# A graph layer's spread rows as bytes and 16-bit words, the byte row loaded in two halves

**Profiler page.** How to read it: one execution, slowest core, us unless ns; L and a number is a source line. 1 busy time by engine, 2 the same in 40 slices (tenths; PEclk the granted TensorE clock), 3 DMA queues, 4 the chain that set the end, 5 groups by cost and what they waited for, 6 DMA issues and landing times. The chain is left out here.

```text
span 4567.8 us, 101244 instructions
## 1 busy us (share of the span) xinstructions
PE 3912.2 (86%) x34025; PEld 3100.9 (68%) x34025; DVE 2232.6 (49%) x3146; ACT 1547.0 (34%) x4094; POOL 3632.8 (80%) x2908
## 2 busy tenths in 40 slices
PE   2998888888888888888889899888888988988887
PEld 2776666666666766667677777666666776766666
DVE  5736665665566444444444444444444444444442
ACT  2343333333333333333333333333333333333334
POOL 6878888888888887888878878888888888888885
PEclk9998879878878788888887887888888888888887
DMA  5222222222222222222222222222222222222221
GB/s 157 67 64 50 52 55 54 49 57 51 52 51 51 54 56 51 54 54 51 51 55 53 53 55 51 55 51 54 51 54 54 52 53 56 52 51 54 52 54 34
DMA packets 271468, 254.10 MB, mean 56 GB/s; under 512 B 118818, under 2 KB 170163, under 8 KB 271035
## 3 DMA queue, kind: packets, MB, share of 16 engines
q1 hardware_dynamic: 179297, 157.32, 13.4%
q0 software_dynamic: 91104, 93.41, 10.9%
q10 hardware_dynamic: 884, 0.99, 0.1%
HBM read 237.53 MB, written 12.28 MB: 55 GB/s over the span
## 5 line engine op out<-in xcount | busy, mean ns | idle before, releaser
L167 POOL DMA_INDIRECT B_g<-B_tab,idx x2845 | 3608.2, 1268 | 872.9 <-issue 840.5
L970 DVE TENSOR_TENSOR big<-bank,big 33x42 f32 x806 | 154.9, 192 | 2247.1 <-PE bank L753 1929.9
L801 PE MATMUL bank<-ident,B_g 128*64 128x128 f32 x6448 | 630.8, 327 | 522.0 <-DMA B_g<-B_tab,idx 520.9
L760 PE MATMUL bank<-w,h 128*128 128x64 f32 x6448 | 1025.6, 310 | 0.0
L760 PEld LDWEIGHTS bank<-w,h 128*128 128x128 f32 x6448 | 907.1, 218 | 112.5 <-issue 34.4
L993 DVE TENSOR_TENSOR S_oh<-low_r,blk_col 128x2304 bf16<-128x2304 f32 x379 | 967.0, 2551 | 0.0
L827 ACT ACTIVATE h<-bank 128x256 f32<-128x256 f32 x806 | 309.1, 384 | 1619.4 <-PE bank L760 1603.5
L801 PEld LDWEIGHTS bank<-ident,B_g 128*64 128x64 f32 x6448 | 447.3, 163 | 600.3 <-DMA B_g<-B_tab,idx 568.4
L812 PE MATMUL bank<-B_l,S_oh 128*128 128x192 bf16 x6822 | 803.3, 286 | 8.1 <-ACT src_T L868 4.1
L812 PEld LDWEIGHTS bank<-B_l,S_oh 128*128 128x128 bf16 x6822 | 687.2, 114 | 119.3 <-issue 100.2
L837 ACT ACTIVATE h<-bank,b2c 128x512 f32<-128x512 f32 x806 | 553.7, 687 | 445.5 <-PE bank L785 445.5
(11 more groups left out here) (130 smaller groups left out, 1292.8 us busy)
## 6 DMA issues: line engine op xcount, KB each, us to landing
rel_r<-rel_tab SPq DMA_DIRECT2D x403, 256.0 KB
B_g<-B_tab,idx POOLq DMA_INDIRECT x2845
low_r<-low_tab SPq DMA_DIRECT2D x379, 64.0 KB
A_w<-A_tab SPq DMA_DIRECT2D x403, 15.8 KB
A_tab<-A_p SPq DMA_DIRECT2D x2, 1008.0 KB
big<-zeros SPq DMA_DIRECT2D x5, 322.3 KB
out_dram<-o_sb SPq DMA_DIRECT2D x10, 156.2 KB
big<-in_src SPq DMA_DIRECT2D x4, 384.0 KB
```

What stands on the lines that cost most here:

```text
L167: nc.gpsimd.indirect_dma_start(out=B_g[:, u, j, :], out_offset=None, in_=B_tab[:, :], in_offset=bass.IndirectOffsetOnAxis(ap=idx[:, u, j:j ...
L760: last = nc.tensor.matmul(z3[b][:, j * H3:(j + 1) * H3], h2[:, b, j * P:(j + 1) * P], w3[:], start=False, stop=(j == T - 1))
L801: last = nc.tensor.matmul(z1[b][f * H1:(f + 1) * H1, j * P:(j + 1) * P], B_g[:, u, f * 2 + j, :], ident[:], start=False, stop=(j == 1), ti ...
```

**Timings so far.**

- time, median of 3 runs (lowest to highest): 4568.18 us (4566.33 to 4584.14)
- the profiled execution: time, span: 4569.82 us, 4567.8 us
- TensorE matmul busy: 3912.2 us (86%)
- GpSimd busy: 3632.8 us (80%)
- VectorE busy: 2232.6 us (49%)
- ScalarE busy: 1547.0 us (34%)
- 2845 gathers `B_g<-B_tab,idx`: 3608.2 us busy, mean 1268 ns, idle before them 872.9 us, 840.5 of it "issue"
- 379 `S_oh<-low_r,blk_col`, 128x2304: 967.0 us, mean 2551 ns
- 403 `OT<-rel_r,w_col`, 126x1024: 488.8 us, mean 1213 ns
- moved by DMA: 254.10 MB, mean 56 GB/s

**Reference program.**

```python
h = jnp.maximum(_layernorm(x, axis=-1), 0.0)          # x: 12500 x 32
x_j, x_i = h[src], h[dst]                             # 412500 edges, dst sorted
msg = jnp.concatenate([x_i, x_j - x_i], axis=-1)
h = jax.nn.relu(msg @ W1 + b1)                        # 64
h = jax.nn.relu(h @ W2 + b2)                          # 128
h = jax.nn.relu(h @ W3 + b3)                          # 64
m = h @ W4 + b4                                       # 32
s = jax.ops.segment_sum(m, dst, num_segments=12500)
cnt = jax.ops.segment_sum(jnp.ones(412500), dst, num_segments=12500)
return x + s / jnp.maximum(cnt, 1.0)[:, None]
```

**Modification.** The row of window positions is kept as bytes instead of bf16, and the row of low sources as 16-bit integers instead of fp32, in DRAM and in SBUF. The byte row is loaded in two halves of 512: the first with `A_w` at the even group of a unit, the second, with the row of low sources, at the odd group. ScalarE makes one more converted copy in each of the four rounds.

```diff
-    rel_tab = dram("rel_tab", (UA * S,), bf16)
-    low_tab = dram("low_tab", (UA * LC,), fp32)
+    rel_tab = dram("rel_tab", (UA * S,), u8)
+    low_tab = dram("low_tab", (UA * LC,), i16)
...
-                rel_r = fsb("rel_r", [P, RR, S], bf16)
-                low_r = fsb("low_r", [P, RR, LC])
+                rel_r = fsb("rel_r", [P, RR, S], u8)
+                low_r = fsb("low_r", [P, RR, LC], i16)
...
+                low_e = fsb("low_e", [QP, LC], i16)
...
-                        if u % 2 == 1:
-                            return
-                        if isinstance(g, int) and n == NU2:
+                        if isinstance(g, int) and g == NU:
                             sp.wait_ge(back_out, 32)
...
-                        unless_zero(sp, ot_ready, n - RR + 1)
-                        sp.sem_inc(turn_sp, 1)
-                        first = sp.value_load(base_row[0:1, bass.ds(n, 1)], min_val=0, max_val=N - W)
-                        sp.dma_start(A_w[:, v, :], A_tab[bass.ds(first * 3, KA), :]).then_inc(a_in[v], 16)
-                        sp.dma_start(rel_r[:, s, :], rel_tab[bass.ds(n * S, S)].partition_broadcast(P)).then_inc(rel_in[s], 16)
-                        if packed(g):
-                            sp.dma_start(low_r[:, s, :], low_tab[bass.ds(n * LC, LC)].partition_broadcast(P)).then_inc(low_in[s], 16)
+
+                        def rel_half(h):
+                            sp.dma_start(rel_r[:, s, h * GE:(h + 1) * GE],
+                                         rel_tab[bass.ds(n * S + h * GE, GE)].partition_broadcast(P)).then_inc(rel_in[s], 16)
+
+                        if u % 2 == 0:
+                            unless_zero(sp, ot_ready, n - RR + 1)
+                            sp.sem_inc(turn_sp, 1)
+                            first = sp.value_load(base_row[0:1, bass.ds(n, 1)], min_val=0, max_val=N - W)
+                            sp.dma_start(A_w[:, v, :], A_tab[bass.ds(first * 3, KA), :]).then_inc(a_in[v], 16)
+                            rel_half(0)
+                        else:
+                            unless_zero(sp, o_ready, g - 2 * RR + 1)
+                            sp.sem_inc(turn_sp, 1)
+                            rel_half(1)
+                            if packed(g):
+                                sp.dma_start(low_r[:, s, :], low_tab[bass.ds(n * LC, LC)].partition_broadcast(P)).then_inc(low_in[s], 16)
...
+                            nc.scalar.activation(low_e[:], src_u[:, HC:S], ACT.Copy).then_inc(conv_b, 1)
                             nc.scalar.activation(rel_e[:], rel_u, ACT.Copy).then_inc(conv_b, 1)
...
-                            dve.wait_ge(rel_in[w % RR], (n + 1 - w % RR) * (16 // RR) + 16)
+                            dve.wait_ge(rel_in[w % RR], (n + 1 - w % RR) * (32 // RR) + 32)
```

More of the change, by code:

```diff
@@ L8, in build @@
     fp32, bf16, i32 = mybir.dt.float32, mybir.dt.bfloat16, mybir.dt.int32
+    i16, u8 = mybir.dt.int16, mybir.dt.uint8
     ACT = mybir.ActivationFunctionType
@@ L201, in build @@
             src_f = rel_f = scr[0:Q0, 0, :]
-            rel_h = scr[0:Q0, 1, :].bitcast(bf16)[:, 0:S]
+            rel_h = scr[0:Q0, 1, :].bitcast(u8)[:, 0:S]
             chk = psb("chk", [QP, 2 + RC])
@@ L636, in build @@
                 p_l = fsb("p_l", [QP, S], i32)
-                rel_e = fsb("rel_e", [QP, S], bf16)
+                rel_e = fsb("rel_e", [QP, S], u8)
+                low_e = fsb("low_e", [QP, LC], i16)
                 src_d, rel_d = p_l[:].bitcast(fp32), p_h[:].bitcast(fp32)
@@ L855, in step @@
                             rows = slice(r * QP + q0, (r + 1) * QP)
-                            act.wait_ge(conv, 2 * r + 1)
-                            act.dma_start(low_tab.rearrange("(n e) -> n e", e=LC)[rows, :], src_d[q0:QP, HC:S]).then_inc(back_out, 16)
-                            act.wait_ge(conv_b, r + 1)
+                            act.wait_ge(conv_b, 2 * r + 1)
+                            act.dma_start(low_tab.rearrange("(n e) -> n e", e=LC)[rows, :], low_e[q0:QP, :]).then_inc(back_out, 16)
+                            act.wait_ge(conv_b, 2 * r + 2)
                             act.dma_start(rel_tab.rearrange("(n e) -> n e", e=S)[rows, :], rel_e[q0:QP, :]).then_inc(back_out, 16)
@@ L919, in pack @@
                             link(nc.vector.tensor_tensor_scan(cum[:], ones_f[0:QP, :].to_broadcast([QP, S]), low[:], -1.0, ALU.mult, ALU.add))
-                            unless_zero(dve, conv_b, r)
+                            unless_zero(dve, conv_b, 2 * r)
                             unless_zero(dve, conv, 2 * r)
```

**Predicted.** The prediction took GpSimd, issuing the gathers, as the bound. From 4568 us it took off 12 us (0.03 us a unit over 403 units) for a shift of phase, giving 4556 us, with a range of 4485 to 4615 us.

**Outcome.** About level: a run takes 0.41% less time than it did.

The kernel after took 4543.06 us (median of 11 executions) where the kernel before took 4564.98 us in the same comparison: a ratio of 0.9959, with a 95% interval of 0.9947 to 0.9972. That is 22 us, or 0.41%.

The account below looks back on a forecast made before the run.

Parts of the forecast that it names:

- GpSimd sets the pace; the bytes are no limit: Gather issue on GpSimd: 399 of 400 us filled, so it never rests; hardware-issued transfers take 13.4% of DMA engines' time.
- Neither VectorE operation gets faster, so the stalls stay: One-hots S_oh (2.54 us) and OT (1.22 us) on VectorE: same length, so gathers still lose some 2.1 us.
- the shift of phase: S_oh's start between two gathers moves, saving 0.03 us a unit over 403 units, 12 us.
- The step that failed: Gathers that land earlier let the matmuls and so S_oh start at another moment between two gathers; no landing time given.
- The slower ending: S_oh falls just ahead of a gather more often: 0.13 us more loss per unit, 4620 us; slower by over 0.5%: 0.21.

**Why the prediction was right, and where its reason was not.**

**The main cause.** The kernel is paced by GpSimd, which issues 2845 gathers with nothing but 0.30 us of issue ahead of each, and the change made these gathers shorter: 3608.2 us busy before, 3579.5 and 3583.3 us in two profiled executions after, 28.7 and 24.9 us less. In the medians the kernel gained 22 us: 4564.98 to 4543.06 us, a ratio of 0.9959. From the start of the first gather to the end of the last, the time without a gather is 866.5 to 866.8 us in every kernel profiled, so what changes there is the length of the gathers alone. A gather takes 0.94 us, or longer where VectorE's one-hot S_oh of 2.55 us has started before it: then it ends 0.82 us after S_oh does, and the loss is 2.43 us less the time from the start of S_oh to its own. With the change S_oh started at cheaper moments; the mean loss per S_oh went from 1.77 to 1.71 us (1.72 us in the second profile), 23 us over 379 of them. That the time hangs on this stall is shown by halving S_oh alone from group 64 on, in one execution: the gathers' busy time fell by 463.3 us and the span by 460.2 us, to 4107.6 us. Why S_oh starts at cheaper moments after the change is not shown.

**"GpSimd sets the pace; the bytes are no limit" was right.** It was read from a 400 us window in which 260 gathers and the 0.30 us of issue ahead of each filled 399 us. After the change a like window is filled with 259. The hardware-issued bytes fell by 65 MB, and with the small types alone, loaded whole as before, the same fall of bytes gave a ratio of 0.9998 (0.9983 to 1.0014).

**"Neither VectorE operation gets faster, so the stalls stay" was right as to the operations.** S_oh took 2551 ns from fp32 and 2551 ns from 16-bit words, the other one-hot, OT, 1213 ns from bf16 and 1212 ns from bytes, and a gather still ends 0.82 us after the S_oh that it meets. What moved is the mean stall, by 0.06 us per S_oh.

The Trainium skill says why such a pair can meet at all: in "SBUF — State Buffer", section "Who interferes with whom", a VectorE instruction with two SBUF inputs contends with a GpSimd instruction that reads SBUF. The trace agrees for S_oh with its two inputs in SBUF and a gather that reads its indices there: 0.94 us becomes 2.17 or 2.84 us. No run varied where an operand lies.

The same section of the Trainium skill tells of a probe in which a `tensor_tensor` did not stall a GpSimd DMA, and infers that making the descriptors needs the write interface. Here a `tensor_tensor` does stall the gather, and the measurement decides. For VectorE's 2-port modes that section of the Trainium skill has whoever issues first block the other for the whole instruction. S_oh held off a later gather in that way, but not the reverse: in the kernel before an S_oh that started 0.29 us into a gather ran its usual 2.54 us, and the gather its 0.94.

**The size.** The prediction put the shift of phase at 0.03 us a unit, 12 us in all, and 4556 us. It measured 28.7 / 403 = 0.07 us a unit in the profiled executions, and 22 us in the medians. The step was mis-sized by about two. Its 0.03 us came from no row, and its text had called it an estimate of little confidence in the sign: that the sign came out right was luck.

**The step that failed** is the reason given for the shift: that gathers which land earlier bring it. The landing did move, from 1.48 to 1.41 us after a gather's end in the mean. But with the small types alone, each row loaded whole, it moved to 1.42 us and the time stayed (ratio 0.9998). With 176 KB more queued in each unit, a second load of part of the row that nothing reads, it went the other way, to 1.89 us, and the kernel was faster all the same: 4540.37 us, ratio 0.9962 (0.9950 to 0.9973). Without the spread rows from unit 32 on the landing was 1.22 us and the ratio 0.9943 (0.9924 to 0.9961). So an earlier landing in the mean is neither enough nor needed. What the traces show in its place is that the cost goes by the place of S_oh in the beat of the gathers, one every 1.25 us: in the kernel before the next gather lost 1.22 us where S_oh started within 0.25 us of a gather's start, and 2.03 us where it started 0.75 to 1.00 us behind one. The loss rises along the beat and drops back at its end. S_oh's start in turn depends on matmuls (VectorE's sum ahead of it waited 1929.9 us for them), and those on landings (520.9 us of waits). That other transfers move S_oh along the beat through this chain is argued, not shown. The sign was not to be had from the bytes.

**What stays open.** The smaller types and the load in two halves together gave a ratio of 0.9959 twice, the halves alone 0.9995 and the types alone 0.9998. A threshold in what is queued at once would fit these three (at most 96 KB against 160 and 192 KB), but not the faster kernel with 496 KB. Why the one pattern of landings puts S_oh in a better place than the other was not followed through the matmuls unit by unit, and no run isolates it. The two parts were measured on another chip than the repeat of the change, each against the kernel before on the same chip.

TensorE's clock bears on the place of S_oh too. In the kernel before, S_oh cost 1.87 us in the 135 units where TensorE was granted half its clock (1.2 GHz) 3 us ahead of S_oh's start, and 1.72 us in the 244 units at the full 2.4 GHz; after the change 1.84 us in 153 and 1.63 us in 226. So the gain sits mostly in the units at full clock, and no run held the clock fixed.

The slower ending that the prediction named, S_oh falling just ahead of gathers more often, is the same mechanism with the other sign; none of the runs showed it. Its price, 4620 us, lay above the 4615 us that were to hold the forecast.

**What to carry to other kernels.**

Where an engine is saturated and stalled by another's long instruction, cut that instruction's length before touching transfers: halving S_oh was worth 460 us here, halving the bytes of the spread rows alone nothing that can be measured. The changes that only moved its start against the other engine's beat gave between nothing and 0.57% here; before crediting the thing that was changed, try its parts apart and the opposite of it. Adding 176 KB of useless loads a unit was worth as much as the whole change.

**What was not expected of the hardware.**

- A gather is held off until the VectorE instruction with two SBUF operands is over, and then needs 0.82 us of its 0.94 whatever it waited (the middle 80% of the meeting gathers: 0.81 to 0.82 us). By these figures it is held in its first 0.12 us (0.94 - 0.82); what it waits for there no run shows.
- The types of the operands changed neither the length of the VectorE operation nor the end of the gather that meets it: 2551 ns from fp32 and from 16-bit words, and 0.82 us.
- DMA engines loaded by 22.8% with hardware-issued transfers in place of 13.4% delayed the landings from 1.48 to 1.89 us in the mean, and the gathers' busy time was smaller (3579.0 against 3608.2 us): here, where the issuing engine is the limit, a later landing cost nothing.
- With half of S_oh, TensorE's mean granted clock was 0.889 of full speed where it had been 0.843; its matmul busy time fell from 3912.2 to 3669.7 us with the same 34025 matmuls.
